# A message-passing layer on one core: the sums by node move behind the second layer

## The chip, the cores and the metric

The kernel runs on one core of a Trainium2 chip. The metric is device time in microseconds, the median of several executions. The engines are TensorE (PE in the profile; PEld is its weight load), VectorE (DVE), ScalarE (ACT), GpSimd (POOL) and SyncE (SP). Each has a sequencer of its own, which reads the engine's instructions in order, carries out register operations, branches and waits itself, and pushes the rest into the engine's queue. The profile marks what a sequencer does itself with a q (PEldq, DVEq).

## The reference, cut to what matters

```
e     = relu(edge_attr @ We1 + be1) @ We2 + be2        # 82500 edges x 256, hidden 512
msg   = relu(h[src] + e)                               # h = relu(layernorm(x)), 2500 nodes x 256
out_h = segment_sum(msg, dst, 2500)                    # the edges come sorted by dst
x     = x + relu(((1+eps)*h + out_h) @ Wn1 + bn1) @ Wn2 + bn2
```

## The kernel before

The edges are taken in 162 blocks of 512 (the last has 68). Every fp32 factor of a product is split into two fp32r parts (hi and lo), and a product is three matmuls: hi with hi, hi with lo, lo with hi. For one block b the engines do this:

- **VectorE** `TR` (L699) transposes the edge rows into `eT`; **ScalarE** `E_HI` (L558) rounds it to `eT_hi`; VectorE `E_LO` (L707) subtracts and writes `eT_lo`.
- **TensorE** `M1` (L417 to L434), the first layer: four chunks of 128 hidden units, six matmuls of 512 columns each, into three banks `psH`. ScalarE `HIDDEN` (L567, L571) writes `hid_hi` and `hid` of each chunk; VectorE `HID_LO` (L724) writes `hid_lo`. `hid` has two buffers, so ScalarE's third chunk waits (L570) for VectorE's first `HID_LO`, and the fourth for the second.
- TensorE `M2` (L436 to L449), the second layer: 48 matmuls of 256 columns into two banks `psM`. VectorE `MSG` (L727 to L744) adds the gathered node rows in two halves (`pre`, L732); ScalarE `MSG_HI` (L578) writes the relu of each half; VectorE then takes two further bf16 parts off it (L743, twice).
- TensorE `AGG` (L463), the sum by node: 16 bf16 matmuls in four column tiles (`sum_window`, L457 to L461) against a selection matrix `sel` into `psA`. VectorE `SEL` (L774) makes `sel`; VectorE `ADD` (L778, L787 twice) adds the sums to two windows of 32 nodes of `acc`, with a wait for its own reduce between them.
- `AGGX` (L475) on TensorE and `ADDX` (L792 and on, its branch L794) on VectorE do further windows, for a block whose edges span more than that. Both are an `If` on a register (`more`), behind which a running count is raised (L484, L812). The register is read from the tile `win_row` with a `value_load`: in `AGG` on TensorE (L464), in `windows` on VectorE (L760, L761).

The stages are staggered by hand. TensorE's loop (L501, 79 passes of two blocks) does, for block b: `M1(b)`, `AGG(b-2)`, `M2(b-1)`, `AGGX(b-2)`. VectorE's `iteration(b)` (L901 to L910; two to a pass of the loop at L927, one ahead of it, one behind) does: `TR(b+1)`, `windows(b-2)`, `HID_LO(b)`, `ADD(b-2)`, `E_LO(b+1)`, `SEL(b-1)`, `MSG(b-1)`, `ADDX(b-2)`. ScalarE's order is `HIDDEN(b)`, `E_HI(b+1)`, `MSG_HI(b-1)`. Once, ahead of TensorE's loop (L496 to L499), a sum stands directly behind a second layer and ahead of a first one: `M2(1)`, `AGG(0)`, `AGGX(0)`, then the loop is entered with `M1(3)`. After the edges the same two layers run over the nodes.

Semaphores tie this together: `M1(b)` waits for `elo_done` (`E_LO(b)`) and for the banks to be read; `M2(b)` for `HID_LO(b)` and for the `pre` halves of the block before; `AGG(b)` for the three parts of the messages, `sel`, and the `ADD` of the block before; `E_LO` waits for `E_HI`; `ADD(b)` for `AGG(b)`.

Of the kernel before, what the change touches and what calls it, by code (L numbers as in the profile page):

```python
# [52 lines left out]
J = EB // P  # L53
# [4 lines left out]
BLOCKS = -(-EDGES // EB)  # L58
LEFT = EDGES - (BLOCKS - 1) * EB
JL = -(-LEFT // P)  # L60
# [3 lines left out]
NW = WIN * P // Q  # L64
# [11 lines left out]
def gnn_program(nc, x, src, dst, edge, We1, be1, We2, be2, Wn1, bn1, Wn2, bn2, eps, out):  # L76
    assert SKIP * SL == JL * P - LEFT and WIN % J == 0 and BLOCKS % 2 == 0 and JL <= 2 and BLOCKS > P and EB == 4 * P
    ctx = ExitStack()
    with ctx:
# [62 lines left out]
        win_row = sb("win_row", [P, 4 * BLOCKS], I32)  # L142
# [261 lines left out]
        @block.tensor  # L404
        def _(pe):
            pe.wait_ge(ident_done, 1)

            def index_T(tab, banks, ready, done):

                pe.wait_ge(ready, 1)  # L410
                for c in range(2):
                    for j in range(J):
                        last = nc.tensor.transpose(
                            banks[c][:, j * P:(j + 1) * P], tab[:, c, j * P:(j + 1) * P], ident[:, :])
                    last.then_inc(done, 1)

            def M1(b, par, kind, first=False, sets=J):  # L417
                hi, lo = w1[kind]
                n = sets * P
                pe.wait_ge(elo_done, b + 1)  # L420
                for m in range(KH):

                    if m == 3:
                        pe.wait_ge(hfull_done, 4 * b + 1)
                    elif not first:
                        pe.wait_ge(hfull_done, 4 * b if m == 0 else 4 * b - 3 + m)
                    ps = psH[H_BANK[m]][:, 0:n]
                    c = slice(m * P, (m + 1) * P)
                    for k in range(KF):
                        nc.tensor.matmul(ps, hi[:, k, c], eT_hi[par][:, k, 0:n], start=(k == 0), stop=False)  # L430
                        nc.tensor.matmul(ps, hi[:, k, c], eT_lo[par][:, k, 0:n], start=False, stop=False)  # L431
                        last = nc.tensor.matmul(ps, lo[:, k, c], eT_hi[par][:, k, 0:n],  # L432
                                                start=False, stop=(k == KF - 1))
                    last.then_inc(m1_done, 1)  # L434

            def M2(b, par, kind, first=False, sets=J):  # L436
                hi, lo = w2[kind]
                pe.wait_ge(hlo_done, 4 * b + 4)
                for j in range(sets):
                    if j % 2 == 0 and not first:  # L440
                        pe.wait_ge(pre_done, 2 * b - 1 + j // 2)
                    ps = psM[j // 2][:, j % 2, :]
                    c = slice(j * P, (j + 1) * P)
                    for k in range(KH):
                        nc.tensor.matmul(ps, hid_hi[par][:, k, c], hi[:, k, :], start=(k == 0), stop=False)  # L445
                        nc.tensor.matmul(ps, hid_hi[par][:, k, c], lo[:, k, :], start=False, stop=False)  # L446
                        last = nc.tensor.matmul(ps, hid_lo[par][:, k, c], hi[:, k, :],  # L447
                                                start=False, stop=(k == KH - 1))
                    last.then_inc(m2_done, 1 if j + 1 < sets else 1 + J - sets)  # L449

            extra = pe.alloc_register("pe_further_windows")
            pe.reg_mov(extra, 0)

            def sum_window(par, s, sets):

                for j in range(sets):
                    for t in range(P // Q):  # L457
                        last = nc.tensor.matmul(psA[t * Q:(t + 1) * Q, :, :], s[:, j, :],  # L458
                                                msg_top[par][:, j, :, t * FQ:(t + 1) * FQ],
                                                start=(j == 0), stop=(j == sets - 1), tile_position=(0, t * Q))  # L460
                return last  # L461

            def AGG(b, par, first=False, sets=J):  # L463
                more = pe.value_load(win_row[0:1, bass.ds(4 * b + 1, 1)], min_val=0, max_val=NW - 1)  # L464
                before = pe.snap(extra, min_val=0, max_val=BLOCKS * NW)
                pe.wait_ge(mlo_done, 2 * b + 2)
                pe.wait_ge(sel_done, b + 1)

                if not first:
                    pe.wait_ge(added, b)  # L470
                    pe.wait_ge(addedx, before + 1)
                sum_window(par, sel[par], sets).then_inc(agg_done, 1)
                return before, more

            def AGGX(b, par, state, sets=J):  # L475

                before, more = state
                with pe.If(more > 0):
                    with pe.Fori(1, more + 1) as w:
                        pe.wait_ge(added, b + 1)  # L480
                        pe.wait_ge(selx_done, before + w)
                        pe.wait_ge(addedx, before + w)
                        sum_window(par, sel_x, sets).then_inc(aggx_done, 1)
                pe.reg_add(extra, extra, more)  # L484

            index_T(dst_f, dst_banks, dst_float, dst_T)
            index_T(src_f, src_banks, src_float, src_T)
            pe.wait_ge(wlo_done, 1)
            M1(0, 0, "e", first=True)
            M1(1, 1, "e")  # L490
            pe.wait_ge(wlo_done, 2)
            pe.wait_ge(src_cols, 2)
            M2(0, 0, "e", first=True)

            M1(2, 0, "e")
            M2(1, 1, "e")  # L496
            pe.wait_ge(wrow_in, 16)
            state = AGG(0, 0, first=True)
            AGGX(0, 0, state)  # L499

            with pe.Fori(0, LOOP) as i:  # L501
                for u in range(2):
                    b = 2 * i + 3 + u
                    M1(b, 1 - u, "e")
                    state = AGG(b - 2, 1 - u)
                    M2(b - 1, u, "e")
                    AGGX(b - 2, 1 - u, state)
            b = BLOCKS - 1
            M1(b, 1, "e", sets=JL)
            state = AGG(b - 2, 1)  # L510
            M2(b - 1, 0, "e")
            AGGX(b - 2, 1, state)
            M2(b, 1, "e", sets=JL)
            for par, sets in ((0, J), (1, JL)):
                state = AGG(b - 1 + par, par, sets=sets)
                AGGX(b - 1 + par, par, state, sets)

            pe.wait_ge(wlo_done, 3)
            for g in range(GROUPS + 1):
                b = BLOCKS + g  # L520
                if g < GROUPS:
                    M1(b, b % 2, "n")
                if g > 0:
                    if g == 1:
                        pe.wait_ge(wlo_done, 4)
                    M2(b - 1, (b - 1) % 2, "n")
# [139 lines left out]
        def _(dve):  # L666
# [51 lines left out]
            def HID_LO(b, par, first=False, chunks=range(KH), sets=J):  # L718
                for m in chunks:
                    dve.wait_ge(hfull_done, 4 * b + m + 1)  # L720
                    if m == 0 and not first:
                        dve.wait_ge(m2_done, 4 * b - 4)
                    n = sets * P
                    nc.vector.tensor_tensor(hid_lo[par][:, m, 0:n], hid[:, m % 2, 0:n],  # L724
                                            hid_hi[par][:, m, 0:n].bitcast(F32), ALU.subtract).then_inc(hlo_done, 1)
# [20 lines left out]
            extra = dve.alloc_register("dve_further_windows")  # L746
# [17 lines left out]
            further = dve.alloc_register("dve_further_window")  # L764
# [15 lines left out]
            def ADD(b, w):  # L780
                w_first, _ = w
                w_next = window_at(w_first, 1, NW)
                dve.wait_ge(agg_done, b + 1)
                sum_pieces().then_inc(sum_done, 1)
                dve.wait_ge(sum_done, b + 1)
                for w, mask in ((w_first, in_first), (w_next, in_next)):
                    last = nc.vector.scalar_tensor_tensor(window(w), summed[:, :], mask[:, bass.ds(b, 1)], window(w),  # L787
                                                          ALU.mult, ALU.add)
                last.then_inc(added, 1)
# [111 lines left out]
            def iteration(b, half, u):  # L901

                TR(b + 1, half + u, 1 - u)
                w = windows(b - 2)
                HID_LO(b, u)
                ADD(b - 2, w)
                E_LO(b + 1, 1 - u)
                SEL(b - 1, 1 - u)
                MSG(b - 1, half - 1 + u, 1 - u)
                ADDX(b - 2, w)  # L910

            TR(3, 1, 1)
            HID_LO(2, 0, chunks=(0, 1))
# [4 lines left out]
            w = windows(0)  # L918
# [11 lines left out]
            b = BLOCKS - 1  # L930
# [81 lines left out]
```

## Time and profile before

| what | value |
|---|---|
| median of 3 runs | 2051.13 us (2050.99 to 2051.27) |
| the profiled execution's own time | 2054.36 us |
| its span | 2052.5 us |
| PE busy | 2001.4 us, 98% |
| PEld busy | 1742.2 us, 85% |
| DVE busy | 1636.1 us, 80% |
| ACT busy | 1220.3 us, 59% |
| POOL busy | 849.3 us, 41% |
| granted TensorE clock, mean | 0.991 |

The profiled execution took 1.9 us beyond its span, and 3.2 us more than the median. A matmul's end is modelled, so TensorE's pace is read from the distances between starts. A busy share says nothing of what an engine's own instructions wait for in each other.

### The profile page before, as it was taken

To read this page: it belongs to the slowest core of one execution; us is meant where nothing else is said; L and a number is where in the kernel's file an instruction comes from. 1 tells how busy PE (TensorE), PEld (TensorE's weight loads), DVE (VectorE), ACT (ScalarE), POOL (GpSimd) and SP (SyncE) were. 2 spreads that over 40 slices of the span, in tenths; PEclk is the share of its full clock that TensorE was granted. 3 is DMA by queue.
4 is the path that set the end of the run, shared out by engine and by line. 5 is a ranking of instruction groups with operands and counts; after the bars stand their busy time and mean duration, and the time that the engine had idled before them with its cause. 6 is when DMAs were issued, how large, how long until landed. Compare 5 with 4: busy or idle time off the path is not lost.

```text
span 2052.5 us, 45934 instructions
## 1 busy us (share of the span) xinstructions
PE 2001.4 (98%) x14584; PEld 1742.2 (85%) x14585; DVE 1636.1 (80%) x2412; ACT 1220.3 (59%) x1847; POOL 849.3 (41%) x828
## 2 busy tenths in 40 slices
PE   4899999999999999999999999999999999999969
PEld 4788888888888888888888888888888888888858
DVE  8887888888788788878878878888887887888775
ACT  4665665665666566566566656656656665665643
POOL 4544443444444444344344444434444444443410
PEclk9999999999999999999999999999999999999989
DMA  7455554444444444434444444444444444444222
GB/s 172 114 107 100 97 103 88 82 91 93 82 87 94 85 84 92 89 82 88 96 82 87 94 85 84 91 90 82 88 96 82 86 93 87 84 91 91 64 62 80
DMA packets 396737, 186.03 MB, mean 91 GB/s; under 512 B 363684, under 2 KB 375024, under 8 KB 396722
## 3 DMA queue, kind: packets, MB, share of 16 engines
q1 hardware_dynamic: 362962, 99.03, 26.6%
q0 software_dynamic: 31104, 84.98, 17.3%
q10 hardware_dynamic: 2656, 1.84, 0.4%
q8 instruction: 8, 0.13, 0.0%
q14 instruction: 7, 0.06, 0.0%
HBM read 177.95 MB, written 5.19 MB: 89 GB/s over the span
## 4 chain that ended last, share of the span: by engine, by line
PE 95%; DVE 2%; DMA 1%; SPq 1%; issue 1%; ACT 0%; POOL 0%; ACTq 0%; DVEq 0%; POOLq 0%
PE psM L445 17%; PE psM L446 15%; PE psM L447 15%; PE psH L430 15%; PE psH L432 15%; PE psH L431 15%; PE psA L458 4%; DVE xh L862 1%; DMA xh<-in_x_dram 0%; SPq L275 0%; DMA h_rows<-h_sb 0%; DVE acc L943 0%; DMA hg<-h_rows,idx_now 0%; SPq L268 0%; POOL hg L368 0%
## 5 line engine op out<-in xcount | busy, mean ns | idle before, releaser
L368 POOL DMA_INDIRECT hg<-h_rows,idx_now x648 | 796.9, 1230 | 281.5 <-issue 153.9
L445 PE MATMUL psM<-w2e_hi,hid_hi 128*128 128x256 f32 x2580 | 741.3, 287 | 2.6 <-DVE pre L732 2.6
L447 PE MATMUL psM<-w2e_hi,hid_lo 128*128 128x256 f32 x2580 | 724.5, 281 | 0.0
L446 PE MATMUL psM<-w2e_lo,hid_hi 128*128 128x256 f32 x2580 | 724.4, 281 | 0.0
L430 PE MATMUL psH<-eT_hi,w1e_hi 128*128 128x512 f32 x1296 | 516.2, 398 | 17.0 <-DVE eT_lo L707 13.9
L571 ACT ACTIVATE hid<-psH,b1e 128x512 f32<-128x512 f32 x648 | 442.7, 683 | 149.2 <-DVE hid_lo L724 149.2
L578 ACT ACTIVATE msg<-pre 128x512 f32<-128x512 f32 x322 | 203.4, 632 | 548.9 <-DVE pre L732 548.9
L724 DVE TENSOR_TENSOR hid_lo<-hid,hid_hi 128x512 fp32r<-128x512 f32 x664 | 439.5, 682 | 106.5 <-ACT hid L571 105.9
L431 PE MATMUL psH<-eT_lo,w1e_hi 128*128 128x512 f32 x1296 | 514.3, 397 | 0.0
L432 PE MATMUL psH<-eT_hi,w1e_lo 128*128 128x512 f32 x1296 | 513.8, 396 | 0.0
L445 PEld LDWEIGHTS psM<-w2e_hi,hid_hi 128*128 128x128 f32 x2580 | 487.0, 189 | 29.6 <-issue 29.5
L743 DVE TENSOR_TENSOR msg<-msg 128x1024 f32<-128x1024 f32 x324 | 395.4, 1220 | 141.1 <-ACT msg L578 123.6
L446 PEld LDWEIGHTS psM<-w2e_lo,hid_hi 128*128 128x128 f32 x2580 | 487.4, 189 | 0.0
L447 PEld LDWEIGHTS psM<-w2e_hi,hid_lo 128*128 128x128 f32 x2580 | 486.5, 189 | 0.0
L567 ACT ACTIVATE hid_hi<-psH,b1e 128x512 fp32r<-128x512 f32 x648 | 444.2, 685 | 58.1 <-PE psH L432 5.6
L362 POOL COPY idx_now<-src_col 128x4 int32 (+1 forms) x162 | 30.1, 186 | 812.5 <-DVE pre L732 802.7
L732 DVE TENSOR_TENSOR pre<-psM,hg 128x512 f32<-128x512 f32 x322 | 220.7, 686 | 108.5 <-PE psM L447 106.7
L430 PEld LDWEIGHTS psH<-eT_hi,w1e_hi 128*128 128x128 f32 x1296 | 245.3, 189 | 70.9 <-DVE eT_lo L707 13.8
L432 PEld LDWEIGHTS psH<-eT_hi,w1e_lo 128*128 128x128 f32 x1296 | 245.4, 189 | 60.1
L431 PEld LDWEIGHTS psH<-eT_lo,w1e_hi 128*128 128x128 f32 x1296 | 245.7, 190 | 52.0
L707 DVE TENSOR_TENSOR eT_lo<-eT,eT_hi 128x1024 fp32r<-128x1024 f32 x167 | 203.3, 1217 | 5.8 <-ACT eT_hi L558 5.8
L699 DVE STREAM_TRANSPOSE eT<-e_in 128x1024 f32<-128x1024 f32 x162 | 200.5, 1238 | 0.8 <-DMA e_in<-in_edge_attr_dram 0.8
(97 smaller groups left out, 838.2 us busy)
## 6 DMA issues: line engine op xcount, KB each, us to landing
e_in<-in_edge_attr_dram SPq DMA_DIRECT2D x644, 128.0 KB, 4.1
hg<-h_rows,idx_now POOLq DMA_INDIRECT x648
h_rows<-h_sb SPq DMA_DIRECT2D x5, 512.0 KB, 2.9
h_sb<-xh SPq DMA_DIRECT2D x16, 160.0 KB, 4.8
out_dram<-pre SPq DMA_DIRECT2D x9, 256.0 KB, 2.1
xh<-in_x_dram SPq DMA_DIRECT2D x4, 512.0 KB, 7.4
hg<-in_x_dram SPq DMA_DIRECT2D x4, 512.0 KB, 4.2
hg<-in_L_gnn_We_dram ACTq DMA_DIRECT2D x4, 128.0 KB, 2.7
```

Of the source, the lines that this page charges most:

```text
L368: pool.indirect_dma_start(out=hg[par][:, j, :], out_offset=None, in_=htab, in_offset=bass.IndirectOffsetOnAxis(ap=idx_now[par][:, j:j + 1] ...
L430: nc.tensor.matmul(ps, hi[:, k, c], eT_hi[par][:, k, 0:n], start=(k == 0), stop=False)
L431: nc.tensor.matmul(ps, hi[:, k, c], eT_lo[par][:, k, 0:n], start=False, stop=False)
L432: last = nc.tensor.matmul(ps, lo[:, k, c], eT_hi[par][:, k, 0:n], start=False, stop=(k == KF - 1))
L445: nc.tensor.matmul(ps, hid_hi[par][:, k, c], hi[:, k, :], start=(k == 0), stop=False)
L446: nc.tensor.matmul(ps, hid_hi[par][:, k, c], lo[:, k, :], start=False, stop=False)
L447: last = nc.tensor.matmul(ps, hid_lo[par][:, k, c], hi[:, k, :], start=False, stop=(k == KH - 1))
L567: nc.scalar.activation(hid_hi[par][:, m, 0:n], psH[H_BANK[m]][:, 0:n], ACT.Relu, bias=b1[kind][:, m:m + 1])
L571: nc.scalar.activation(hid[:, m % 2, 0:n], psH[H_BANK[m]][:, 0:n], ACT.Relu, bias=b1[kind][:, m:m + 1]).then_inc(hfull_done, 1)
L724: nc.vector.tensor_tensor(hid_lo[par][:, m, 0:n], hid[:, m % 2, 0:n], hid_hi[par][:, m, 0:n].bitcast(F32), ALU.subtract).then_inc(hlo_done, 1)
L732: nc.vector.tensor_tensor(pre[q][:, :, :], psM[q][:, :, :], hg[par][:, 2 * q:2 * q + 2, :], ALU.add).then_inc(pre_done, 1)
L743: nc.vector.tensor_tensor(m[:, 0:sets, c + 1, :], m[:, 0:sets, c, :], top[:, 0:sets, c, :], ALU.subtract).then_inc(done, 2)
```

## The change

TensorE: `AGG` no longer reads the register. `further(b)` reads it, and `so_far()` takes the running count. The read comes ahead of `M2`, the sum behind it, and the `If` of `AGGX` behind the first chunk of the next block's `M1`. In the loop the number read is kept in a register `owed`. At the end of the edges (`M1(161)`, `AGG(159)`, `M2(160)`, ...) the sum stays behind the first layer. VectorE: in `iteration`, `ADD` and `ADDX` move behind `MSG`, and `SEL` moves behind both; `E_LO` is directly behind `HID_LO`.

```diff
-            def M1(b, par, kind, first=False, sets=J):
+            def M1(b, par, kind, first=False, sets=J, after_one=None):
...
                     last.then_inc(m1_done, 1)
+                    if m == 0 and after_one is not None:
+                        after_one()
...
-            def AGG(b, par, first=False, sets=J):
-                more = pe.value_load(win_row[0:1, bass.ds(4 * b + 1, 1)], min_val=0, max_val=NW - 1)
-                before = pe.snap(extra, min_val=0, max_val=BLOCKS * NW)
+            def further(b):
+
+                return pe.value_load(win_row[0:1, bass.ds(4 * b + 1, 1)], min_val=0, max_val=NW - 1)
+
+            def so_far():
+
+                return pe.snap(extra, min_val=0, max_val=BLOCKS * NW)
+
+            def AGG(b, par, before=None, sets=J):
                 pe.wait_ge(mlo_done, 2 * b + 2)
                 pe.wait_ge(sel_done, b + 1)
 
-                if not first:
+                if before is not None:
                     pe.wait_ge(added, b)
                     pe.wait_ge(addedx, before + 1)
                 sum_window(par, sel[par], sets).then_inc(agg_done, 1)
-                return before, more
-
-            def AGGX(b, par, state, sets=J):
-
-                before, more = state
+
+            def AGGX(b, par, more, sets=J):
+
+                before = so_far()
                 with pe.If(more > 0):
...
-            state = AGG(0, 0, first=True)
-            AGGX(0, 0, state)
+            more = further(0)
+            AGG(0, 0)
+            AGGX(0, 0, more)
+
+
+            owed = pe.alloc_register("pe_owed_windows")
+            pe.reg_mov(owed, 0)
+
+            def rest(b, par):
+                more = pe.snap(owed, min_val=0, max_val=NW - 1)
+                AGGX(b, par, more)
 
             with pe.Fori(0, LOOP) as i:
                 for u in range(2):
                     b = 2 * i + 3 + u
-                    M1(b, 1 - u, "e")
-                    state = AGG(b - 2, 1 - u)
+                    M1(b, 1 - u, "e", after_one=lambda: rest(b - 3, u))
+                    pe.reg_mov(owed, further(b - 2))
                     M2(b - 1, u, "e")
-                    AGGX(b - 2, 1 - u, state)
+                    before = so_far()
+                    AGG(b - 2, 1 - u, before)
             b = BLOCKS - 1
-            M1(b, 1, "e", sets=JL)
-            state = AGG(b - 2, 1)
+            M1(b, 1, "e", sets=JL, after_one=lambda: rest(b - 3, 0))
+            more, before = further(b - 2), so_far()
+            AGG(b - 2, 1, before)
             M2(b - 1, 0, "e")
-            AGGX(b - 2, 1, state)
+            AGGX(b - 2, 1, more)
...
                 HID_LO(b, u)
+                E_LO(b + 1, 1 - u)
+                MSG(b - 1, half - 1 + u, 1 - u)
                 ADD(b - 2, w)
-                E_LO(b + 1, 1 - u)
+                ADDX(b - 2, w)
                 SEL(b - 1, 1 - u)
-                MSG(b - 1, half - 1 + u, 1 - u)
-                ADDX(b - 2, w)
```

## Rows read from the trace of the kernel before

**Rows 1.** Waits of TensorE, whole run (in total us, times, longest us).

```profile
PE psH L430 <- DVE eT_lo L707: 19.9, 4, 8.0
```

**Rows 2.** Timeline of TensorE, one block (start us, us, engine line, out<-in).

```profile
1008.50 0.39 PE L432 MATMUL psH<-eT_hi,w1e_lo 128*128 128x512 f32 x1
1008.81 0.53 PE L458 MATMUL psA<-msg,sel 128*32 128x192 bf16 x16
1009.27 0.38 PE L445 MATMUL psM<-w2e_hi,hid_hi 128*128 128x256 f32 x1
```

**Rows 3.** Timeline of TensorE, first and last regular block's start.

```profile
83.85 0.40 PE L430 MATMUL psH<-eT_hi,w1e_hi 128*128 128x512 f32 x1
...
1946.31 0.40 PE L430 MATMUL psH<-eT_hi,w1e_hi 128*128 128x512 f32 x1
```

**Rows 4.** Timeline of VectorE, one block.

```profile
1003.32 0.69 DVE L732 TENSOR_TENSOR pre<-psM,hg 128x512 f32<-128x512 f32 x1 [0.56 <-PE psM L447]
...
1007.25 1.24 DVE L699 STREAM_TRANSPOSE eT<-e_in 128x1024 f32<-128x1024 f32 x1
1008.41 1.25 DVE L724 TENSOR_TENSOR hid_lo<-hid,hid_hi 128x512 fp32r<-128x512 f32 x2
...
1011.58 0.35 DVE L778 TENSOR_REDUCE summed<-psA 128x64 f32<-128x192 f32 x1
1012.10 0.28 DVE L787 SCALAR_TENSOR_TENSOR acc<-summed,in_first,acc 128x64 f32 x1 [0.17 <-DVE summed L778]
1012.50 1.22 DVE L707 TENSOR_TENSOR eT_lo<-eT,eT_hi 128x1024 fp32r<-128x1024 f32 x1
1013.63 0.28 DVE L774 TENSOR_TENSOR sel<-node_id,val_col 128x128 bf16<-128x128 f32 x1
```

**Rows 5.** Timeline of TensorE, the one sum behind a second layer.

```profile
70.91 0.53 PE L458 MATMUL psA<-msg,sel 128*32 128x192 bf16 x16
71.80 0.49 PE L430 MATMUL psH<-eT_hi,w1e_hi 128*128 128x512 f32 x1 [0.36 <-issue]
72.13 0.39 PE L431 MATMUL psH<-eT_lo,w1e_hi 128*128 128x512 f32 x1
72.36 0.39 PE L432 MATMUL psH<-eT_hi,w1e_lo 128*128 128x512 f32 x1
```

**Rows 6.** TensorE's sequencer: the loop's branch of one pass.

```profile
L501 PEldq COMPARE_BRANCH  x1: 203/203/203, 1001.4 to 1001.4; - x1
L501 PEldq FUSED_REGOPS  x1: 56/56/56, 1001.7 to 1001.7; - x1
```

**Rows 7.** Timeline of VectorE, both halves of `pre` back to back.

```profile
72.63 1.28 DVE L732 TENSOR_TENSOR pre<-psM,hg 128x512 f32<-128x512 f32 x2
...
77.15 1.24 DVE L699 STREAM_TRANSPOSE eT<-e_in 128x1024 f32<-128x1024 f32 x1
```

**Rows 8.** VectorE's sequencer, blocks of rows 4 and 9 (ns min/median/max, first to last).

```profile
L794 DVEq COMPARE_BRANCH  x1: 56/56/56, 1006.1 to 1006.1; - x1
L722 DVEq EVENT_SEMAPHORE  x1: 21/21/21, 1008.0 to 1008.0; - x1
L794 DVEq COMPARE_BRANCH  x1: 56/56/56, 1018.1 to 1018.1; - x1
L722 DVEq ALU_OP  x1: 40/40/40, 1020.4 to 1020.4; - x1
L760 DVEq TENSOR_LOAD <-win_row x162: 303/309/551, 67.7 to 1980.6; - x162
```

**Rows 9.** Timeline of VectorE, the block with its loop's branch.

```profile
1019.21 1.24 DVE L699 STREAM_TRANSPOSE eT<-e_in 128x1024 f32<-128x1024 f32 x1
1020.45 1.29 DVE L724 TENSOR_TENSOR hid_lo<-hid,hid_hi 128x512 fp32r<-128x512 f32 x2
```

**Rows 10.** Timeline of ScalarE, the block of rows 9.

```profile
1021.18 0.69 ACT L571 ACTIVATE hid<-psH,b1e 128x512 f32<-128x512 f32 x1 [1.00 <-DVE hid_lo L724]
...
1022.90 1.06 ACT L558 CAST eT_hi<-eT 128x1024 fp32r<-128x1024 f32 x1
```

More of the change, by code:

```diff
@@ L503, in _ @@
                     b = 2 * i + 3 + u
-                    M1(b, 1 - u, "e")
-                    state = AGG(b - 2, 1 - u)
+                    M1(b, 1 - u, "e", after_one=lambda: rest(b - 3, u))
+                    pe.reg_mov(owed, further(b - 2))
                     M2(b - 1, u, "e")
-                    AGGX(b - 2, 1 - u, state)
+                    before = so_far()
+                    AGG(b - 2, 1 - u, before)
             b = BLOCKS - 1
-            M1(b, 1, "e", sets=JL)
-            state = AGG(b - 2, 1)
+            M1(b, 1, "e", sets=JL, after_one=lambda: rest(b - 3, 0))
+            more, before = further(b - 2), so_far()
+            AGG(b - 2, 1, before)
             M2(b - 1, 0, "e")
-            AGGX(b - 2, 1, state)
+            AGGX(b - 2, 1, more)
             M2(b, 1, "e", sets=JL)
             for par, sets in ((0, J), (1, JL)):
-                state = AGG(b - 1 + par, par, sets=sets)
-                AGGX(b - 1 + par, par, state, sets)
+                more, before = further(b - 1 + par), so_far()
+                AGG(b - 1 + par, par, before, sets)
+                AGGX(b - 1 + par, par, more, sets)
             pe.wait_ge(wlo_done, 3)
```

## The prediction

> **What bounds the kernel now.** I read the busy table first: TensorE 98%, VectorE 80%, ScalarE 59%. Then TensorE's waits: over the whole run it waited for `E_LO` four times, 19.9 us in all [rows 1], and a single block shows no stall: `M1` runs up to its last matmul at 1008.50, the sum starts at 1008.81, `M2` at 1009.27 [rows 2]. The first layers of blocks 4 and 160 start at 83.85 and 1946.31 [rows 3], so 156 blocks took 11.94 us each, 23.88 us for a pass of the loop. TensorE sets the time. A sum costs it 0.46 us from its start to the next layer's [rows 2].
>
> The next question is how far the other engines are from that. What is to be seen is the 0.56 us for which VectorE waits in each block for the second layer's end [rows 4]: that is VectorE's whole reserve. So a change to VectorE's order has to be followed around VectorE's own circle, and the busy share of 80% says nothing of it, since the circle holds waits for ScalarE and for its own sequencer.
>
> **TensorE's part of the change.** Nothing is removed but order. The sum moves behind `M2`; the order `M2`, sum, `M1` exists once already [rows 5]. There the sum starts at 70.91 and the first layer at 71.80, that is 0.89 us later, where 0.46 is the usual distance; the 0.43 us between are marked "issue", and the sequencer spent them on a first, slow branch and register steps behind the sum. The sequencer does not get past the sum until the sum begins. In the changed loop that holds once a pass, for the loop's own branch: 0.3 us from the branch to the next step [rows 6], then 0.1 to the wait for `elo_done` and 0.1 to the load, 0.5 in all, 0.04 more than 0.46. Bounds 0 and 0.43 us a pass. I take 0.08, near the warm branch [rows 6] and not the first one [rows 5], since each later pass finds it warm: 79 x 0.08 = 6 us, if TensorE still sets the time. The `If` behind the first chunk is covered by that chunk's six matmuls of 0.23 us [rows 5]; without them it would cost some 0.3 us a block. The register load ahead of `M2` is covered by the matmuls of `M1` in the queue, as it is now ahead of the sum. No block in this data has further windows (the profile holds no instruction of their bodies), so the moved `If` is a branch only.
>
> **VectorE's part.** Two things move in front of `TR` of the next iteration: `ADD` and `SEL`. `E_LO` comes earlier by 0.92 us, the length of `ADD` (1011.58 to 1012.50) [rows 4], but it needs `E_HI`. I walk the circle from the first half of `pre` to the next one.
>
> - From there through both halves, ScalarE's relu and the two subtractions to the next instruction: 72.63 to 77.15, 4.52 us when no half waits for TensorE [rows 7].
> - That next instruction was `TR`; now it is the reduce of `ADD`. Its first add comes 0.52 us later [rows 4], because the sequencer stands in the wait for the reduce. All that follows in the program can only be read from there on: this is the step that decides.
> - From the first add the sequencer goes through the second add (0.2), then `SEL` (0.1), and the stretch from the branch L794 to the wait ahead of `HID_LO`, which is 1.9 us (1006.1 to 1008.0) and, with the loop's branch in it, 2.3 us (1018.1 to 1020.4) [rows 8], plus 0.1 to its start. The two register loads of `windows` take 0.3 us each [rows 8] and make up a third of it. Now this stretch lies beside 1.1 us of subtraction and 1.16 us of `TR` (1007.25 to 1008.41) [rows 4] and just fits; in the block with the branch it does not quite (1019.21 to 1020.45, 1.24) [rows 9]. Changed, it lies beside the second add, `SEL` (0.28) and `TR`, and sticks out. So reduce to `HID_LO`: 0.52 + 0.2 + 0.1 + 1.9 + 0.1 = 2.8 us, and 3.2 with the branch.
> - ScalarE's third chunk waits for that first `HID_LO`: 1020.45 to 1021.18, 0.73 us; from there 1.72 us to `E_HI`, which takes 1.06 [rows 10]. `E_LO` then follows after about 0.15 us (0.17 is the like hand-over inside `ADD` [rows 4]). Sum 3.66.
> - `E_LO` to the next `pre`: 1.13 us (1012.50 to 1013.63) [rows 4].
>
> The circle is 4.52 + 2.8 + 3.66 + 1.13 = 12.11 us, and 12.51 with the branch: 24.62 us a pass. TensorE needs 23.88 [rows 3], or 23.96 with its own branch. VectorE's circle becomes the bound, with ScalarE inside it, and TensorE waits for `E_LO` at every `M1`. TensorE's 0.08 is then hidden, as are the moved sums. Cost: (24.62 - 23.88) x 79 = 58.5 us. At the end of the edges `HID_LO(161)` stands behind `ADD` and `SEL`: 1.1 us more. Sum +59.6 us: 2054.4 + 59.6 = 2114.0 for an execution like the profiled one, which ran 3.2 us over the median; from the median, 2110.7.
>
> Bounds of what the trace doesn't show: the hand-over to `E_LO` 0 to 0.17 us; the three sequencer steps in front of L794 (0.3) between 0.1 and 0.4. Low ends together give 23.9 us a pass, high ends 24.9. Half way down is 24.3 (+31 us), the top +79.
>
> The Trainium skill, page "Runtime: NRT & Kernel Launch", section "Instruction fetch mechanics", puts a register load at about 200 ns; the row has 303 to 309. With the page's figure four loads a pass would shorten the circle to 24.2 us, an estimate of 2079 us. The row decides.
>
> **The rivals.** *First, TensorE stays the bound.* If VectorE's queue takes instructions so far ahead that the register work is hidden, the reduce to `HID_LO` is `ADD` 0.92, `SEL` 0.28 and `TR` 1.16, 2.36 us, and the circle 11.67 us, under 11.94. Then only TensorE's branch counts: +6 us, 2057. For it: the present circle hides 1.9 us of such work nearly whole. Against it: in that circle the sequencer is ahead by a 1.1 us subtraction and `TR`, and the wait for the reduce takes this lead away; and the work sticks out already in the block with the branch [rows 9]. In its favour stands the Trainium skill, page "Advanced Engine Details and Errata", section "Engine Queue Depths": eight places for VectorE.
>
> *Second, faster.* The place is the first matmul behind the sum. In `M2` it pays for its weight load; `M1`'s matmuls are twice as long and could cover it. It would save 0.10 us a block (0.33 against 0.23 [rows 5]), 158 x 0.10 = 16 us, less 6 for the branch: 2041. It decides only if the circle stays under 11.94 us as in the first rival. Against it: that very order exists, and its first matmul takes 0.33 [rows 5].
>
> **How the numbers follow.** A measurement of this kernel can tell about 0.2%, 4 us, from no change. The circle as the bound: 0.76, with 2080 to 2130 as its own range. TensorE as the bound with its branch: 0.16, at 2057, and about half of it within 4 us of no change. The faster case: 0.08. The range has to take in the first rival to leave out no more than 2 in 10: 2055 to 2130. Faster 0.08, same 0.08, slower 0.84.
>
> **What would show it.** Right: TensorE waits for `E_LO` about 158 times, 0.2 us and 0.6 us in turn, some 60 us in all; starts of `M1` 12.1 and 12.5 us apart; VectorE no longer waits for the second layer, but is idle ahead of `HID_LO` for 0.4 to 0.9 us; the branch of `ADDX` lies behind `ADD`, 0.2 us behind the first add; `E_LO` starts right behind `E_HI`. Wrong: starts of `M1` still 11.94 apart, VectorE still waiting for TensorE, and a TensorE gap of kind "issue" behind each second sum; or a first matmul of `M1` of 0.23 us.

## The result and the profile after

The changed kernel takes **2142.54 us** (2141.34 to 2143.32, 4 runs) against 2051.2 us of the kernel before (2050.99 to 2053.36, 4 runs): ratio 1.0442, 95% interval 1.0424 to 1.046. It is 91 us slower. I had forecast 2110.7 us, with 2055 to 2130 as the range: the direction and the engine came out as foretold, the size did not, and the result lies 12.5 us above the range.

The profiled execution's span is 2141.5 us, 89.0 us over that of before. The busy table of the kernel after:

```profile
PE 2011.3 (94%) x14584; PEld 1765.1 (82%) x14585; DVE 1667.7 (78%) x2412; ACT 1211.3 (57%) x1847; POOL 803.4 (38%) x828
```

The chain that ended last, by engine. In the kernel before TensorE held 95% of it; now no engine does:

```profile
PE 31%; DVE 26%; issue 21%; ACT 12%; DVEq 8%; DMA 1%; SPq 1%; ACTq 0%; POOL 0%; POOLq 0%
```

Work is handed around between three engines, and 29% of the chain is "issue" and VectorE's sequencer (DVEq), where nothing is computed. The waits after (total us, times, longest):

```profile
PEld psH L430 <- issue: 123.6, 161, 6.2
...
PE psH L430 <- DVE eT_lo L726: 93.0, 131, 7.6
DVE hid_lo L743 <- issue: 62.1, 157, 1.1
...
DVE eT L718 <- issue: 34.9, 77, 0.7
```

TensorE waited for `eT_lo` 4 times before [rows 1] and does so 131 times now. The row of its weight loads (PEld) runs beside that of the matmuls and is not added to it. The last row stands 77 times, once a pass: ahead of `TR`, where VectorE waited only once in the whole run before, 0.8 us for a transfer. The timeline of VectorE, one pass of two blocks, the sum's reduction (L797) first:

```profile
1002.14 0.35 DVE L797 TENSOR_REDUCE summed<-psA 128x64 f32<-128x192 f32 x1
...
1005.01 1.29 DVE L743 TENSOR_TENSOR hid_lo<-hid,hid_hi 128x512 fp32r<-128x512 f32 x2 [0.35 <-issue]
...
1008.65 1.23 DVE L726 TENSOR_TENSOR eT_lo<-eT,eT_hi 128x1024 fp32r<-128x1024 f32 x1 [0.34 <-ACT eT_hi L577]
1009.79 1.28 DVE L751 TENSOR_TENSOR pre<-psM,hg 128x512 f32<-128x512 f32 x2
...
1014.32 0.35 DVE L797 TENSOR_REDUCE summed<-psA 128x64 f32<-128x192 f32 x1
...
1015.41 0.29 DVE L793 TENSOR_TENSOR sel<-node_id,val_col 128x128 bf16<-128x128 f32 x1
1016.15 1.25 DVE L718 STREAM_TRANSPOSE eT<-e_in 128x1024 f32<-128x1024 f32 x1 [0.45 <-issue]
1017.83 1.29 DVE L743 TENSOR_TENSOR hid_lo<-hid,hid_hi 128x512 fp32r<-128x512 f32 x2 [0.43 <-issue]
...
1021.48 1.23 DVE L726 TENSOR_TENSOR eT_lo<-eT,eT_hi 128x1024 fp32r<-128x1024 f32 x1 [0.35 <-ACT eT_hi L577]
```

The circle can be read off by subtraction: reduce to `HID_LO` 2.87 us in the first block and 3.51 in the second, `HID_LO` to `E_LO` 3.64 and 3.65, `E_LO` to `pre` 1.14, `pre` to the next reduce 4.53. `pre` no longer waits for the second layer. In the kernel before it did so in nearly every block, 0.56 us in the block of [rows 4], 0.76 us in the next one and 0.68 us on the mean:

```profile
DVE pre L732 <- PE psM L447: 106.7, 157, 0.8
```

That reserve is gone. The timeline of TensorE, one sum and the first matmuls of the next first layer, and the starts of the first layers of blocks 4 and 160:

```profile
85.81 0.50 PE L430 MATMUL psH<-eT_hi,w1e_hi 128*128 128x512 f32 x1
...
1009.33 0.53 PE L460 MATMUL psA<-msg,sel 128*32 128x192 bf16 x16
1010.01 0.49 PE L430 MATMUL psH<-eT_hi,w1e_hi 128*128 128x512 f32 x1 [0.16 <-DVE eT_lo L726]
1010.34 0.40 PE L431 MATMUL psH<-eT_lo,w1e_hi 128*128 128x512 f32 x1
...
2035.27 0.49 PE L430 MATMUL psH<-eT_hi,w1e_hi 128*128 128x512 f32 x1
```

From the sum to the first layer it is 0.68 us here (1009.33 to 1010.01) and 1.35 us in the next block, where 0.46 was usual [rows 2]: 0.22 and 0.89 us longer in turn.

(2035.27 - 85.81) / 78 = 24.99 us a pass, where it was 23.88 [rows 3]. The difference, 1.11 to 1.12 us, times 79 passes is 88 us, the whole difference of the spans within 1 us. Nothing of note lies outside the loop.

### The profile page after: what moved, and what is told of

The parts are those of the page before. It is cut to its first block, busy times and chain, and to the rows that moved or that the text cites. A ratio compares the mean times of both kernels' runs of the same rounds, so it can differ in the third digit from the quotient of the medians.

```text
span 2141.5 us, 46176 instructions
## 1 busy us (share of the span) xinstructions
PE 2011.3 (94%) x14584; PEld 1765.1 (82%) x14585; DVE 1667.7 (78%) x2412; ACT 1211.3 (57%) x1847; POOL 803.4 (38%) x828
## 4 chain that ended last, share of the span: by engine, by line
PE 31%; DVE 26%; issue 21%; ACT 12%; DVEq 8%; DMA 1%; SPq 1%; ACTq 0%; POOL 0%; POOLq 0%
DVE msg L762 7%; DVE pre L751 7%; PE psH L430 6%; PE psM L447 5%; PE psM L449 5%; PE psM L448 5%; PE psH L431 5%; PE psH L432 5%; ACT eT_hi L577 5%; ACT hid L590 4%; DVE hid_lo L743 4%; DVE eT_lo L726 3%; ACT msg L597 3%; DVEq L780 3%; DVEq L779 3%
## 5 line engine op out<-in xcount | busy, mean ns | idle before, releaser
L368 POOL DMA_INDIRECT hg<-h_rows,idx_now x648 | 750.9, 1159 | 281.5 <-issue 153.9
L447 PE MATMUL psM<-w2e_hi,hid_hi 128*128 128x256 f32 x2580 | 725.9, 281 | 5.1 <-DVE pre L751 5.1
L430 PE MATMUL psH<-eT_hi,w1e_hi 128*128 128x512 f32 x1296 | 530.1, 409 | 94.8 <-DVE eT_lo L726 87.0
L597 ACT ACTIVATE msg<-pre 128x512 f32<-128x512 f32 x322 | 198.1, 632 | 328.2 <-DVE pre L751 328.1
L751 DVE TENSOR_TENSOR pre<-psM,hg 128x512 f32<-128x512 f32 x322 | 206.5, 683 | 2.2 <-DMA hg<-h_rows,idx_now 2.1
```

The lines of the kernel that those rows point to most:

```text
L368: pool.indirect_dma_start(out=hg[par][:, j, :], out_offset=None, in_=htab, in_offset=bass.IndirectOffsetOnAxis(ap=idx_now[par][:, j:j + 1] ...
L751: nc.vector.tensor_tensor(pre[q][:, :, :], psM[q][:, :, :], hg[par][:, 2 * q:2 * q + 2, :], ALU.add).then_inc(pre_done, 1)
```

## The experiments

My theory was that VectorE's circle sets the pass, with the register work of `windows` and of the loop's branch open in it. The rivals: TensorE's new order costs the time by itself, or the branch and the place of `SEL` cost something of their own. All ratios are to the kernel before, timed beside each. The edits are shown cut to what matters. The kernel before had medians of 2051.86, 2051.85 and 2052.31 us in the three groups of runs.

**VectorE's new order alone** (TensorE as before):

```
-                ADD(b - 2, w)
                 E_LO(b + 1, 1 - u)
-                SEL(b - 1, 1 - u)
                 MSG(b - 1, half - 1 + u, 1 - u)
+                ADD(b - 2, w)
                 ADDX(b - 2, w)
+                SEL(b - 1, 1 - u)
```

> VectorE's new order of work alone; TensorE's order as before. Theory A (the circle of VectorE and ScalarE sets the time, TensorE's order has no part in it): about 2142 us, starts of the first layer 12.2 and 12.8 us apart in turn, TensorE waiting for eT_lo. Theory B (the two orders cost together: the sums behind the second layer hold the next first layer back): clearly under 2142, 2080 to 2110.

Measured: 2142.5 us (2141.6 to 2143.99), ratio 1.0442 (1.0424 to 1.0459). The same as the full change to 0.1 us. TensorE's part is hidden entirely, and the whole cost is VectorE's order. First layers start 12.16 and 12.83 us apart in turn, as expected. In the chain that ended last TensorE has 4% here, where the full change, of the same length, showed 31%; VectorE, ScalarE, VectorE's sequencer and "issue" have 94%. So TensorE is not needed in the circle that sets the time.

**TensorE's new order alone** (VectorE keeps its order; its addition comes one block later, since the sum does; the additions ahead of and behind the loop are moved to match):

```
             def iteration(b, half, u):
                 TR(b + 1, half + u, 1 - u)
-                w = windows(b - 2)
+                w = windows(b - 3)
                 HID_LO(b, u)
+                ADD(b - 3, w)
+                ADDX(b - 3, w)
                 E_LO(b + 1, 1 - u)
-                MSG(b - 1, half - 1 + u, 1 - u)
-                ADD(b - 2, w)
-                ADDX(b - 2, w)
                 SEL(b - 1, 1 - u)
+                MSG(b - 1, half - 1 + u, 1 - u)
```

> TensorE's new order alone. VectorE keeps its old order, with ADD and ADDX one block later, since the sum now comes later: HID_LO(b), ADD(b-3), ADDX(b-3), E_LO(b+1), SEL(b-1), MSG(b-1). Theory A: TensorE is the bound again and pays only for its loop's branch behind every second sum, 0.04 to 0.10 us a pass: 2053 to 2059 us. Theory B (the sums behind the second layer cost of themselves): over 2070 us. If the first matmul of the first layer covered its weight load: 2035 to 2045 us.

Measured: 2064.26 us (2063.72 to 2065.14), ratio 1.006 (1.0043 to 1.0077). That is 12.4 us, above the 2053 to 2059 us that I expected. TensorE's timeline shows where; the first sum has no branch behind it, the second stands ahead of the loop's branch:

```profile
995.49 0.53 PE L460 MATMUL psA<-msg,sel 128*32 128x192 bf16 x16
995.95 0.50 PE L430 MATMUL psH<-eT_hi,w1e_hi 128*128 128x512 f32 x1
...
1007.44 0.53 PE L460 MATMUL psA<-msg,sel 128*32 128x192 bf16 x16
1008.03 0.49 PE L430 MATMUL psH<-eT_hi,w1e_hi 128*128 128x512 f32 x1
1008.37 0.39 PE L431 MATMUL psH<-eT_lo,w1e_hi 128*128 128x512 f32 x1
```

0.46 us and 0.59 us from the sum to the first layer. TensorE's sequencer behind that second sum:

```profile
L517 PEldq ALU_OP  x1: 32/32/32, 1007.5 to 1007.5; - x1
L517 PEldq COMPARE_BRANCH  x1: 207/207/207, 1007.6 to 1007.6; - x1
L517 PEldq FUSED_REGOPS  x1: 56/56/56, 1007.8 to 1007.8; - x1
```

Before, the loop's branch was two steps, the branch and one behind it [rows 6]; now a step of the loop count stands by itself ahead of the branch, and both only start once the sum does (1007.44). My 0.5 us counted from the branch; it starts some 0.12 us behind the sum. 0.13 to 0.15 us x 79 is 10 to 12 us. The first matmul of the first layer is 0.34 us ahead of the next (1008.03 to 1008.37), with 0.23 between those that follow [rows 5]: it holds back the next one as in the one place of before, and the faster rival falls.

**Half of TensorE's branches** (as the run above, with four blocks in a pass of TensorE's loop; `block(b, u)` is the body of the old loop for one block):

```
-            with pe.Fori(0, LOOP) as i:
-                for u in range(2):
...
+            block(3, 0)
+            block(4, 1)
+            with pe.Fori(0, LOOP // 2) as i:
+                for v in range(4):
+                    block(4 * i + 5 + v, v % 2)
```

> e3_tensor_order (TensorE's new order alone) with four blocks in a pass of TensorE's loop: 40 branches fewer. Theory A (what TensorE's new order costs is the edge behind the loop's branch, 0.60 us from the sum's start to the first matmul of the next first layer against 0.46): 40 x 0.15 = 6 us less than e3, about 2058 us (2056 to 2060). Rival (the register steps of the branch on further sums cost it in every block): as e3, 2063 to 2065.

Measured: 2059.61 us (2056.63 to 2061.31), ratio 1.0036 (1.0023 to 1.0048). 4.7 us less and within the range expected of the edge behind the branch; the wide spread leaves a share of it open.

**The register loads covered** (both orders new; the loads of `windows` stand behind the two halves of `pre`, ahead of the wait for ScalarE's relu):

```
                 TR(b + 1, half + u, 1 - u)
-                w = windows(b - 2)
                 HID_LO(b, u)
                 E_LO(b + 1, 1 - u)
-                MSG(b - 1, half - 1 + u, 1 - u)
+                w = MSG(b - 1, half - 1 + u, 1 - u, ahead=lambda: windows(b - 2))
                 ADD(b - 2, w)
```

> The kernel after, with the two register loads of `windows` moved from behind TR to behind the two halves of `pre`, where VectorE's sequencer waits for ScalarE anyway. Theory A (register work behind the wait inside ADD is what lengthened the circle): from the reduce to HID_LO 0.42 and 0.52 us shorter, the circle 24.06 instead of 25.0 us a pass, 2142 - 0.94 x 79 = 2068 us. Theory C (ADD and SEL as instructions of VectorE lengthened it, the register work is covered): no change, 2142 us.

Measured: 2066.98 us (2064.19 to 2067.37), ratio 1.0069 (1.0052 to 1.0086). 75.6 us of the 91 come back from moving `windows`, and the 2068 us expected of theory A are met. The edit moves more than the loads: each of the two takes about 0.31 us and has register steps around it, and both together are some 1.3 us of sequencer time a block. In its timeline `HID_LO` follows `TR` without a gap, even in the block with the branch:

```profile
1001.43 0.35 DVE L799 TENSOR_REDUCE summed<-psA 128x64 f32<-128x192 f32 x1
...
1003.25 1.25 DVE L718 STREAM_TRANSPOSE eT<-e_in 128x1024 f32<-128x1024 f32 x1 [0.45 <-issue]
1004.42 1.25 DVE L743 TENSOR_TENSOR hid_lo<-hid,hid_hi 128x512 fp32r<-128x512 f32 x2
```

Reduce to `HID_LO` is 2.99 us there and was 3.51; in the other block it is 2.45 and was 2.87. TensorE's waits for `E_LO` are again those of before, but the chain that ended last goes through TensorE for 9% only:

```profile
PE psH L430 <- DVE eT_lo L726: 19.3, 4, 7.7
```

```profile
issue 35%; DVE 29%; ACT 15%; PE 9%; DVEq 9%; DMA 1%; ACTq 1%; SPq 1%; POOL 0%; POOLq 0%
```

VectorE does not wait for the second layer either. The two circles are level here, at 24.03 us a pass ((1959.01 - 84.81) / 78, from the starts of the first layers of blocks 4 and 160), and this run cannot tell which one sets it. TensorE caps what can come back, so the 75.6 us are the least that the register work of `windows` cost.

What is left over the kernel before, 15 us, is near the 12.4 us of TensorE's order alone.

**The loop turned as well** (as the run above, with VectorE's loop cut so that its branch lies behind `E_LO`):

```
             with dve.Fori(0, LOOP - 1) as i:
-                for u in range(2):
-                    iteration(2 * i + 4 + u, i + 2, u)
+                back(2 * i + 4, i + 2, 0)
+                front(2 * i + 5, i + 2, 1)
+                back(2 * i + 5, i + 2, 1)
+                front(2 * i + 6, i + 3, 0)
```

Here `front` is `TR`, `HID_LO` and `E_LO`; `back` is the rest of an iteration.

> e2_loads_covered with VectorE's loop turned, so that its branch lies behind E_LO (1.2 us long) and no longer between SEL and TR. Theory A: both blocks of a pass then have the shorter circle of about 11.75 us, under TensorE's 11.94 to 11.98, and TensorE is the bound again: 2053 to 2060 us. Theory C (instructions, not register work): no change against e2_loads_covered.

Measured: 2064.84 us (2063.47 to 2065.95), ratio 1.006 (1.0044 to 1.0077). A miss: I had expected 2053 to 2060, and it is no more than TensorE's order alone. Now the chain that ended last is TensorE's again:

```profile
PE 94%; DVE 2%; issue 1%; DMA 1%; SPq 1%; ACT 0%; DVEq 0%; POOL 0%; ACTq 0%; POOLq 0%
```

Reduce to `HID_LO` is 2.45 us in both blocks, 0.54 less than in the run above for the block that had the branch, and yet a pass still takes 24.03 us. The branch lay open in VectorE's circle, but TensorE was level with that circle, and so moving it bought 2 us at most.

**Half of VectorE's branches** (the kernel after, four blocks in a pass of VectorE's loop):

```
-            with dve.Fori(0, LOOP - 1) as i:
-                for u in range(2):
-                    iteration(2 * i + 4 + u, i + 2, u)
+            with dve.Fori(0, (LOOP - 1) // 2) as i:
+                for v in range(4):
+                    iteration(4 * i + 4 + v, 2 * i + 2 + v // 2, v % 2)
```

> The kernel after with four blocks instead of two in a pass of VectorE's loop: 39 branches instead of 78, nothing else. In the kernel after, the block with the branch is 0.66 us longer than the other. Theory A (VectorE's circle is the bound and the loop's branch lies open in it with 0.66 us): 39 x 0.66 = 26 us less, 2116 us (2113 to 2120). As the prediction had it (0.4 us a branch): 2127 us. Rival (TensorE's order is what costs, the branch is covered): no change, 2140 to 2143.

Measured: 2111.33 us (2111.12 to 2112.53), ratio 1.0291 (1.0275 to 1.0306). 31.2 us less for 39 branches, 0.80 us each; I had expected 0.66 each and 2113 to 2120 us. The block with the branch, in that kernel:

```profile
1022.36 0.35 DVE L797 TENSOR_REDUCE summed<-psA 128x64 f32<-128x192 f32 x1
...
1025.74 1.29 DVE L743 TENSOR_TENSOR hid_lo<-hid,hid_hi 128x512 fp32r<-128x512 f32 x2 [0.44 <-PE psM L449]
```

3.38 us, and 2.85 in a block without one: the remaining branch is also 0.13 us cheaper than the 3.51 of the kernel after, which makes 0.64 + 0.13 = 0.77 of the 0.80. The last experiment but one comes back to it.

**`SEL` back behind `E_LO`** (the kernel after otherwise):

```
                 E_LO(b + 1, 1 - u)
+                SEL(b - 1, 1 - u)
                 MSG(b - 1, half - 1 + u, 1 - u)
                 ADD(b - 2, w)
                 ADDX(b - 2, w)
-                SEL(b - 1, 1 - u)
```

> The kernel after, with SEL back right behind E_LO, so that in the block with VectorE's loop branch nothing but ADDX's register add stands ahead of the step of the loop count. VectorE's circle holds the same operations in both cases. Theory A (the extra 0.32 us of the stretch from the sum's reduction to HID_LO comes from SEL standing between the register add and the loop-count step: the step is no longer fused with the register add and waits until SEL is launched): the stretch falls by SEL's own 0.35 us and another 0.15 to 0.2 in the branch block alone, 79 x 0.17 = 13 us less, about 2129 us (2125 to 2132). Theory B (the extra is the branch itself, whatever stands ahead of it): 2140 to 2143 us. Theory C (the place of SEL matters in every block, since it covers the register steps): slower than the kernel after, above 2146.

Measured: 2119.45 us (2119.28 to 2120.37), ratio 1.0329 (1.0313 to 1.0344). 23 us less for an instruction that stays in the circle and only changes its place; I had expected 13 us less, 2125 to 2132. The block without the branch keeps its length: its reduce to `HID_LO` falls by 0.21 us, and `E_LO` to `pre` grows by 0.20. The block with the branch gains 0.28 us on top: its reduce to `HID_LO` is 3.03 us, 0.37 over the 2.66 of the other block. Its timeline:

```profile
1003.02 0.35 DVE L797 TENSOR_REDUCE summed<-psA 128x64 f32<-128x192 f32 x1
...
1006.05 1.29 DVE L743 TENSOR_TENSOR hid_lo<-hid,hid_hi 128x512 fp32r<-128x512 f32 x2 [0.43 <-PE psM L449]
```

The bracket names the second layer, here, in the run above and in the next one, but that is not what `HID_LO` waits for. `HID_LO(b)` asks for `M2(b-2)`, which had ended long before (by 1018.5, for the `HID_LO` at 1026.32 in the next run); the matmuls named are those of `M2(b-1)`. What ends last is the register step ahead of `HID_LO` on VectorE's sequencer, 0.08 us before its start.

**`ADDX`'s register add behind `SEL`** (the kernel after otherwise; `SEL` stays where the change put it). This splits the last result:

```
-                ADDX(b - 2, w)
+                ADDX(b - 2, w, count=False)
                 SEL(b - 1, 1 - u)
+                dve.reg_add(extra, extra, w[1])
```

> The kernel after, with ADDX's register add taken behind SEL, so that it stands next to the step of the loop count again while SEL stays where the change put it. It splits what e4 gave back (0.27 us a pass). Theory A (the loop count's step costs more when no register step stands right ahead of it in the program: 0.07 us for itself and 0.31 instead of 0.17 us from the branch to the next step): 79 x 0.15 to 0.22 = 12 to 17 us less than the kernel after, 2125 to 2131 us. Theory B (what costs is that the sequencer waits until SEL is launched): 2138 us or more, with 0.31 us from the branch to the next step as before. Nothing of both: 2141 to 2144 us.

Measured: 2111.09 us (2109.49 to 2112.22), ratio 1.0285 (1.0268 to 1.0302). 31.4 us less, twice what I expected, for one register instruction moved by one line. VectorE's sequencer in the block with the branch, kernel after (register add L831, loop L946):

```profile
L831 DVEq ALU_OP  x1: 48/48/48, 1015.2 to 1015.2; - x1
...
L946 DVEq ALU_OP  x1: 40/40/40, 1015.5 to 1015.5; - x1
L946 DVEq COMPARE_BRANCH  x1: 56/56/56, 1015.6 to 1015.6; - x1
L946 DVEq FUSED_REGOPS  x1: 63/63/63, 1015.9 to 1015.9; - x1
```

and with the register add moved (L931, loop L948):

```profile
L931 DVEq FUSED_REGOPS  x1: 58/58/58, 1024.2 to 1024.2; - x1
L948 DVEq COMPARE_BRANCH  x1: 56/56/56, 1024.2 to 1024.2; - x1
L948 DVEq FUSED_REGOPS  x1: 63/63/63, 1024.4 to 1024.4; - x1
```

The loop's own step on its count is gone from the second list: it is one step with the register add now (FUSED_REGOPS). From the branch to the next step it is 0.2 us instead of 0.3. This is how it stood in the kernel before, where the register add (L812) had the loop's branch (L927) right behind it:

```profile
L812 DVEq FUSED_REGOPS  x1: 58/58/58, 1018.3 to 1018.3; - x1
...
L927 DVEq COMPARE_BRANCH  x1: 56/56/56, 1018.4 to 1018.4; - x1
L927 DVEq FUSED_REGOPS  x1: 63/63/63, 1018.5 to 1018.5; - x1
```

It holds in all 78 passes: the median from the branch to the next step is 0.167 us before and with the register add moved, and 0.315 us in the kernel after. The timeline of that block, with the register add moved:

```profile
1023.13 0.35 DVE L797 TENSOR_REDUCE summed<-psA 128x64 f32<-128x192 f32 x1
...
1024.12 0.29 DVE L793 TENSOR_TENSOR sel<-node_id,val_col 128x128 bf16<-128x128 f32 x1
1024.63 1.25 DVE L718 STREAM_TRANSPOSE eT<-e_in 128x1024 f32<-128x1024 f32 x1 [0.21 <-issue]
1026.32 1.29 DVE L743 TENSOR_TENSOR hid_lo<-hid,hid_hi 128x512 fp32r<-128x512 f32 x2 [0.44 <-PE psM L449]
```

Reduce to `SEL` 0.99 us (kernel after 1.09), `SEL` to `TR` 0.51 (0.74), `TR` to `HID_LO` 1.69 (1.68). The total is 3.19 us instead of 3.51, and 2.80 instead of 2.87 in the other block: (0.32 + 0.07) x 79 = 31 us, all of the gain. The 0.07 come from the blocks without the branch, where the register add is again one step with the one that opens `TR` of the next iteration. By the trace's own start times the 0.32 us of the block with the branch are made of 0.10 (the register add no longer stands ahead of `SEL`), 0.15 (from the branch to the next step 0.17 instead of 0.32) and 0.11 (the step behind `SEL` starts 0.03 instead of 0.14 us behind `SEL`'s start), less 0.04 that the fused step and the way from `TR` on take more. For the 0.11 I have no cause; it is also not there in the kernel with half of the branches, which is most of what made that one cheaper than forecast.

**A version that beats both** (from the kernel before). The sums of two blocks stand together behind every second first layer, each with its own slot of `psA`; TensorE's register loads stand ahead of the last chunk of that first layer, and half of VectorE's behind `pre`. VectorE's two `ADD` stand together in every second iteration. TensorE's part of the edit:

```
-                for u in range(2):
-                    b = 2 * i + 3 + u
-                    M1(b, 1 - u, "e")
-                    state = AGG(b - 2, 1 - u)
-                    M2(b - 1, u, "e")
-                    AGGX(b - 2, 1 - u, state)
+                b = 2 * i + 3
+                m0, m1, before = M1(b, 1, "e", ahead=lambda: (further(b - 3), further(b - 2), so_far()))
+                AGG2(b - 3, before)
+                M2(b - 1, 0, "e")
+                AGGX(b - 3, 0, m0, added_by=2)
+                AGGX(b - 2, 1, m1)
+                M1(b + 1, 0, "e")
+                M2(b, 1, "e")
```

> A version of another kind, from the kernel before: the sums of two blocks stand together behind every second first layer (psA with a slot for each), the register loads of TensorE stand ahead of the last chunk of that first layer, those of VectorE in the message step. Removes from every second block TensorE's switch to the sum and back (0.46 us from the sum's start to the next layer's matmul less the sum's own share). If TensorE stays the bound: 0.2 to 0.3 us a pair, 79 x 0.28 = 22 us less, 2029 us (2025 to 2036). If VectorE's two additions on end hold back E_LO, and with it the next first layer: 2050 to 2070.

Measured: 2027.21 us (2026.79 to 2028.79), ratio 0.9881 (0.9866 to 0.9897): 1.2% faster than the kernel before, within the 2025 to 2036 expected. TensorE is the bound (97% busy, 95% of the chain). Its timeline, first layers of blocks 4 and 160 and one pair of sums:

```profile
83.30 0.40 PE L433 MATMUL psH<-eT_hi,w1e_hi 128*128 128x512 f32 x1
...
1018.40 0.40 PE L435 MATMUL psH<-eT_hi,w1e_lo 128*128 128x512 f32 x1
1018.73 0.89 PE L462 MATMUL psA<-msg,sel 128*32 128x192 bf16 x32
1019.55 0.39 PE L449 MATMUL psM<-w2e_hi,hid_hi 128*128 128x256 f32 x1
1019.77 0.28 PE L450 MATMUL psM<-w2e_lo,hid_hi 128*128 128x256 f32 x1
...
1920.24 0.39 PE L433 MATMUL psH<-eT_hi,w1e_hi 128*128 128x512 f32 x1
```

A pair takes 0.82 us to the next layer, where two sums took 2 x 0.46: 0.10 us. The step into a sum is 0.33 us (1018.40 to 1018.73), 0.10 longer than between two matmuls of the first layer, and it is paid once instead of twice, as is the like step at the first matmul behind a sum (1019.55 to 1019.77, 0.22 us instead of 0.12). Together 0.3 us. (1920.24 - 83.30) / 78 = 23.55 us a pass against 23.88 [rows 3]: 0.33 x 79 = 26 us, where the medians differ by 24.6.

## Why the prediction missed

- **VectorE's circle as the new bound: right.** TensorE waits at nearly every first layer, VectorE no longer waits for the second layer, and VectorE's order alone gives the whole 91 us. The sizes of the signs were low with the sum: a first layer comes 0.22 and 0.89 us late in turn, not 0.2 and 0.6, and first layers start 12.17 and 12.84 us apart, not 12.1 and 12.5. One sign was not foretold at all, the 0.45 us that VectorE waits ahead of `TR`.
- **The three plain stretches: right.** `pre` to reduce 4.52 forecast, 4.53 measured; `HID_LO` to `E_LO` 3.66, 3.64 and 3.65; `E_LO` to `pre` 1.13, 1.14.
- **Reduce to `HID_LO`: this is the term that failed.** I priced it at 2.8 us and, with the loop's branch, 3.2 us; it measured 2.87 and 3.51. The 0.31 + 0.07 us x 79 are 30 us. That turns +59.6 us into +90 and puts the result beyond my range, whose bounds left this price at the row of before [rows 8]. The stretch from the branch L794 to `HID_LO` was read in a kernel in which `ADDX`'s register add is followed at once by the loop's step on its count. The change puts `SEL` between them. I counted `SEL` itself at 0.1 us of sequencer time and did not ask what it separates: one step becomes two, and the step behind the branch comes 0.315 us after it instead of 0.167. With the register add moved back next to the loop's step, the same stretch measures 2.80 and 3.19 us and the kernel takes 2111.09 us, where 2110.7 was forecast; with `SEL` taken out from between, the branch costs 0.37 us, forecast 0.4. Both say that the price was right for the old neighbours and wrong for the new ones. Of the 0.32 us, 0.11 stay without a cause, as said above.
- **The register work as the reason that the stretch sticks out: right.** `windows` behind `pre` returns 75.6 us, and VectorE's circle is level with TensorE's again. How much of it the two loads alone are worth was not run. The loads take 0.31 us each in the changed kernel too. The figure of about 200 ns in the Trainium skill, page "Runtime: NRT & Kernel Launch", section "Instruction fetch mechanics", would have given a smaller loss still; the traces do not agree with it, neither before [rows 8] nor after.
- **TensorE's branch: hidden, as forecast, but undersized.** 0.08 us a pass forecast, 0.13 to 0.15 in the run where it decides, since the count of 0.5 us left out what lies between the sum's start and the branch.
- **The rivals.** TensorE staying the bound (2057) fell: its circle of 11.67 us supposed that the register work would be hidden, and it was not. It comes true at 2065 us, once `windows` and VectorE's branch are both moved. The faster case fell on the first matmul, 0.33 us (1010.01 to 1010.34), as in the one place of before [rows 5].
- **The profiled execution against the median:** the two spans differ by 89.0 us, the medians by 91.3, because the profiled execution of before lay above its median.

## What to carry to other kernels

An engine's reserve has to be walked around its own circle, sequencer steps included; a busy share of 80% hid a circle that had 0.68 us a block to spare, on the mean. When a priced stretch of register steps gets new neighbours, its price is not carried over: look which steps are one step now and will be two afterwards, above all at a loop's branch, and keep the last register update next to the end of the loop body. Put register loads, with the steps around them, where their engine waits for another one anyway, here behind `pre`: the two of each block moved there were worth 75 us.

## What the runs showed of the hardware

- A loop's step on its count is one step with a register add when that stands right ahead of it (FUSED_REGOPS, 58 ns). Otherwise it is a step of its own (ALU_OP, 40 ns on VectorE, 32 ns on TensorE), and on VectorE the next step comes 0.315 us behind the branch instead of 0.167, in all 78 passes. Moving one register add by one line changed the kernel by 31.4 us, 0.40 us a pass.
- TensorE's sequencer starts on the steps behind a sum of 32 instructions (16 weight loads, 16 matmuls) only once the sum starts (1007.46 against 1007.44), so a branch of 207 ns behind it lies open: 0.59 us to the next matmul instead of 0.46.
- Each change of TensorE between a layer and the small matmuls of a sum costs about 0.10 us in each direction (0.33 us into the sum where 0.23 is usual, 0.22 behind it where 0.12 is); two sums on end save 0.3 us against two by themselves.
